# Folding the half-filled gathers of each image's last tile, with later dots and up sums and ring slots released by fours

## The edit

The last supertile of an image has six groups instead of eight. Its second tile keeps 64 tokens, but their queries are copied to partitions 64 to 127 as well; the lower 64 partitions fetch the rows of heads 0 to 3 and the upper 64 those of heads 4 to 7, and the up sum adds both halves with two matmuls. Dots and up sums stand one head later in the schedule. GpSimd waits for ring slots four rows at a time, and its loops over supertiles are written out. The stores of the output move one head later too.

```diff
-DOTS_LAG, UPS_LAG = 5, 6
+DOTS_LAG, UPS_LAG = 6, 7
+def folded(f):
+    return f % SUP == SUP - 1
+def groups(f):
+    return NPAIR - 2 if folded(f) else NPAIR
+def nth(f, j=0):
+    return f * NPAIR - 2 * (f // SUP) + j
...
+                def fold_tokens(f):
+                    sp.wait_ge(x2_ready, f + 1)
+                    settled(sp)
+                    sp.dma_start(x2n[TAIL:P, 1, :], x2n[0:TAIL, 1, :]).then_inc(x2_folded, 16)
...
-            def gather(f, first_f, last_rows):
-                for j in range(NPAIR):
-                    a = j // 4
+            def gather(f):
+                for j in range(groups(f)):
+                    a, n = j // 4, nth(f, j)
                     if j % 4 == 0:
                         pool.wait_ge(idx_ready, f * 2 + a + 1)
-                    if not (first_f and j < RING):
-                        pool.wait_ge(up_done, f * PER_UQ + (j - RING + 1) * PAIR // QUAD)
-                    settled(pool)
-                    rows = last_rows if a else P
                     for k in range(PAIR):
                         col = (j % 4) * PAIR + k
+                        if k % QUAD == 0:
+                            if n >= RING:
+                                pool.wait_ge(up_done, (n - RING) * PAIR // QUAD + k // QUAD + 1)
+                            settled(pool)
                         pool.indirect_dma_start(
-                            gat[0:rows, (j % RING) * PAIR + k, :], None, table,
-                            bass.IndirectOffsetOnAxis(ap=idx[a][0:rows, col:col + 1], axis=0),
-                        ).then_inc(rows_in[2 * (j % RING) + k // 8], 16)
+                            gat[:, (n % RING) * PAIR + k, :], None, table,
+                            bass.IndirectOffsetOnAxis(ap=idx[a][:, col:col + 1], axis=0),
+                        ).then_inc(rows_in[2 * (n % RING) + k // 8], 16)
...
-            gather(0, True, P)
-            with pool.Fori(1, SUP - 1) as s:
-                gather(s, False, P)
-            gather(SUP - 1, False, TAIL)
...
+            for f in range(G_ALL):
+                gather(f)
...
+                def slots(n, a):
+                    half = FH * TOPK // 2
+                    return ((0, TAIL, 0, half), (TAIL, P, half, 2 * half)) if folded(n) and a else ((0, P, 0, 2 * half),)
                 def table_rows(n, a):
...
+                    for p0, p1, c0, c1 in slots(n, a):
+                        last = dve.scalar_tensor_tensor(out=idx[a][p0:p1, 0:c1 - c0], in0=picked[p0:p1, 0, c0:c1], scalar=float(NE),
+                                                        in1=picked[p0:p1, 1, c0:c1], op0=ALU.mult, op1=ALU.add)
+                    last.then_inc(idx_ready, 1)
...
-                        pe.matmul(UP[:, :].rearrange("p (q d) -> p q d", q=QUAD), idf[:, :], gat[:, s0:s0 + QUAD, D:2 * D],
-                                  start=(u % 64 == 0), stop=(u % 64 == 64 - QUAD)).then_inc(up_done, 1)
+                        halves = ((0, TAIL), (TAIL, P)) if folded(f) and j >= 4 else ((0, P),)
+                        for p0, p1 in halves:
+                            last = pe.matmul(UP[0:p1 - p0, :].rearrange("p (q d) -> p q d", q=QUAD), idf[:, p0:p1],
+                                             gat[:, s0:s0 + QUAD, D:2 * D], start=(u % 64 == 0 and p0 == 0), stop=(final and p1 == P))
+                        last.then_inc(up_done, 1)
...
-                        if left and h == 2 and p == 3:
+                        if left and h == 3 and p == 3:
                             out_add(0, g - 2)
-                        if h == 6 and p == 3:
+                        if h == 7 and p == 3:
```

More of the change, by code:

```diff
@@ L458, in early_fusion @@
         x2_ready = sem("x2_ready")
+        x2_folded = sem("x2_folded")
         x2_turned = sem("x2_turned")
@@ L769, in supertile @@
                             .then_inc(hres_in, 16)
+                    if sel and h == 0 and folded(g - 1):
+                        fold_tokens(g - 1)
+                    if att and h == 0:
                         if fresh:
@@ L779, in supertile @@
                         place_queries(g + 1, h // 2 - 1)
-                    if left and h in (2, 6):
+                    if left and h in (3, 7):
                         store_out(h // 4)
@@ L944, in gexp @@
                 def gexp(j, f):
-                    act.wait_ge(z_ready, f * NPAIR + j + 1)
+                    act.wait_ge(z_ready, nth(f, j) + 1)
                     act.activation(ge[:, :], gz[:, 2, :], ACT.Exp, scale=-GELU_C).then_inc(e_ready, 1)
@@ L952, in scale_rows @@
                         if k == 0:
-                            act.wait_ge(val_ready, f * NPAIR + j + 1)
-                        row = gat[:, (j % RING) * PAIR + k, D:2 * D]
+                            act.wait_ge(val_ready, nth(f, j) + 1)
+                        row = gat[:, (nth(f, j) % RING) * PAIR + k, D:2 * D]
                         act.activation(row, row, ACT.Copy, scale=gv[:, j % 2, k:k + 1]).then_inc(row_scaled, 1)
@@ L977, in supertile @@
                     j, f = ups_of(h, g - 1)
-                    busy = sel if h >= UPS_LAG else left
+                    busy = (sel if h >= UPS_LAG else left) and j < groups(f)
                     done = 0
@@ L1163, in dot @@
                     if k % 8 == 0:
-                        dve.wait_ge(rows_in[2 * (j % RING) + k // 8], f * 256 + (j // RING + 1) * 128)
-                    row = gat[:, (j % RING) * PAIR + k, 0:D]
+                        dve.wait_ge(rows_in[2 * (nth(f, j) % RING) + k // 8], (nth(f, j) // RING + 1) * 128)
+                    row = gat[:, (nth(f, j) % RING) * PAIR + k, 0:D]
                     dve.tensor_tensor_reduce(row, x2c[:, j // 4, :], row, 1.0, 0.0, ALU.mult, ALU.add,
@@ L1188, in gelu_step @@
                     fill()
-                    dve.wait_ge(gelu_dve, f * NPAIR * GELU_DVE + k)
+                    dve.wait_ge(gelu_dve, nth(f) * GELU_DVE + k)
                 def gelu_arg(j, f):
@@ L1194, in gelu_arg @@
                     x = xd[:, j % 2, :]
-                    dve.wait_ge(dots_done, f * PER_UP + (j + 1) * PAIR)
+                    dve.wait_ge(dots_done, nth(f, j + 1) * PAIR)
                     if j or not zero(f):
-                        dve.wait_ge(val_ready, f * NPAIR + j)
+                        dve.wait_ge(val_ready, nth(f, j))
                     a, c0 = j // 4, (j % 4) * PAIR
@@ L1207, in gelu_val @@
                     k = j * GELU_DVE + 3
-                    dve.wait_ge(e_ready, f * NPAIR + j + 1)
+                    dve.wait_ge(e_ready, nth(f, j) + 1)
                     gelu_step(f, k + 1, dve.tensor_scalar(gz[:, 0, :], ge[:, :], 1.0, None, ALU.add))
@@ L1212, in gelu_val @@
                     if j > 1 or not zero(f):
-                        dve.wait_ge(row_scaled, f * PER_UP + (j - 1) * PAIR)
+                        dve.wait_ge(row_scaled, nth(f, j - 1) * PAIR)
                     dve.tensor_tensor(gv[:, j % 2, :], gz[:, 1, :], gz[:, 3, :], ALU.mult).then_inc(val_ready, 1)
                 def out_add(a, f):
-                    dve.wait_ge(up_done, f * PER_UQ + (a + 1) * 64 // QUAD)
+                    dve.wait_ge(up_done, nth(f, min(4 * a + 4, groups(f))) * PAIR // QUAD)
                     if not zero(f):
@@ L1386, in pick @@
                     kstep(dve.tensor_reduce(picked[:, c, :], o3, AX_X, ALU.add))
+                def slots(n, a):
+                    half = FH * TOPK // 2
+                    return ((0, TAIL, 0, half), (TAIL, P, half, 2 * half)) if folded(n) and a else ((0, P, 0, 2 * half),)
                 def table_rows(n, a):
-                    dve.scalar_tensor_tensor(out=idx[a][:, :], in0=picked[:, 0, :], scalar=float(NE),
-                                             in1=picked[:, 1, :], op0=ALU.mult, op1=ALU.add).then_inc(idx_ready, 1)
+                    for p0, p1, c0, c1 in slots(n, a):
+                        last = dve.scalar_tensor_tensor(out=idx[a][p0:p1, 0:c1 - c0], in0=picked[p0:p1, 0, c0:c1], scalar=float(NE),
+                                                        in1=picked[p0:p1, 1, c0:c1], op0=ALU.mult, op1=ALU.add)
+                    last.then_inc(idx_ready, 1)
                     dve.wait_ge(bexp_ready, n * 2 + a + 1)
@@ L1394, in table_rows @@
                     kstep(dve.reciprocal(wsum[:, :], wsum[:, :]))
-                    kstep(dve.tensor_tensor(wn[:, a, :].rearrange("p (h k) -> p h k", h=FH), wsm[:, 1, :, :],
-                                            wsum[:, :].unsqueeze(2).to_broadcast([P, FH, 8]), ALU.mult))
+                    for p0, p1, c0, c1 in slots(n, a):
+                        h0, h1 = c0 // TOPK, c1 // TOPK
+                        last = dve.tensor_tensor(wn[p0:p1, a, 0:c1 - c0].rearrange("p (h k) -> p h k", h=h1 - h0), wsm[p0:p1, 1, h0:h1, :],
+                                                 wsum[p0:p1, h0:h1].unsqueeze(2).to_broadcast([p1 - p0, h1 - h0, 8]), ALU.mult)
+                    kstep(last)
                     tk.end()
@@ L1408, in supertile @@
```

(23 more changed lines are left out.)

## What the kernel has to compute

```python
h = concat([tokens(x), txt], axis=1)                    # 4 x 3264 x 128
h = h + attention(layernorm(h))                         # 8 heads of 16
q = layernorm(h)
s, idx = top_k(sub_scores(q), 8)                        # two halves of 128 keys a head
best_s, best_pos = top_k(s[0][:, :, None] + s[1][:, None, :], 8)
indices = all_idx[best_pos]                             # 8 heads x 8 rows a token
w_down, w_up = w_down_embed[indices], w_up_embed[indices]
vals = gelu(einsum('nd,nhkd->nhk', q, w_down)) * softmax(best_s)
h = h + einsum('nhk,nhkd->nd', vals, w_up)
```

## Baseline

| | us |
|---|---|
| time, median of 3 (lowest, highest) | 8778.82 (8775.85, 8779.54) |
| profiled execution, its own time | 8793.32 |
| its span | 8791.5 |
| TensorE busy | 7739.1 (88%) |
| VectorE busy | 7503.7 (85%) |
| GpSimd busy | 6444.9 (73%) |
| ScalarE busy | 5558.3 (63%) |
| chain that ended last | POOL 59%, issue 21%, PE 10%, DVE 8% |

### Profiler output for the unedited kernel

How to read it: one execution, slowest core, us unless ns; L and a number is a source line. 1 busy time by engine, 2 the same in 40 slices (tenths; PEclk the granted TensorE clock), 3 DMA queues, 4 the chain that set the end, 5 groups by cost and what they waited for, 6 DMA issues and landing times.

```text
span 8791.5 us, 170644 instructions
## 1 busy us (share of the span) xinstructions
PE 7739.1 (88%) x48139; PEld 3329.6 (38%) x48139; DVE 7503.7 (85%) x36233; ACT 5558.3 (63%) x13872; POOL 6444.9 (73%) x6663
## 2 busy tenths in 40 slices
PE   8899998989999899998899989999998888888873
PEld 4343333333443333433443333433433333333331
DVE  5888888888988888888898888888898888888873
ACT  2666666666666666666666666666666666666652
POOL 2377777777777777777777777777777777777777
PEclk8999999999999999999999999999999999999986
DMA  4244444445434444444634444444553333333332
GB/s 101 68 122 117 117 118 116 118 118 140 116 112 118 116 120 116 118 118 117 151 100 117 118 117 117 118 117 116 135 126 93 111 110 111 110 111 110 110 106 81
DMA packets 578691, 1005.19 MB, mean 114 GB/s; under 512 B 240313, under 2 KB 359036, under 8 KB 577660
## 3 DMA queue, kind: packets, MB, share of 16 engines
q0 software_dynamic: 315392, 856.06, 34.2%
q1 hardware_dynamic: 262396, 138.57, 6.3%
HBM read 948.35 MB, written 45.71 MB: 113 GB/s over the span
## 4 chain that ended last, share of the span: by engine, by line
POOL 59%; issue 21%; PE 10%; DVE 8%; DMA 1%; ACT 0%; POOLq 0%; SPq 0%; DVEq 0%
POOL gathered L820 59%; DVE mxp L1232 3%; PE bank L1605 2%; PE bank L1730 2%; PE bank L1761 1%; PE bank L1630 1%; DVE gathered L1166 1%; DMA gathered<-in_table,idx 1%; PE bank L1649 1%; PE bank L1688 1%; PE bank L1518 1%; DVE shared L1348 0%; DVE shared L1343 0%; DVE xd L1166 0%; PE bank L1640 0%
## 5 line engine op out<-in xcount | busy, mean ns | idle before, releaser
L820 POOL DMA_INDIRECT gathered<-in_table,idx x6656 | 6400.5, 962 | 2329.7 <-issue 2018.4
L987 ACT ACTIVATE probs<-bank 128x512 f32<-128x512 f32 x5408 | 3168.5, 593 | 2060.5 <-PE bank L1761 2005.4
L1232 DVE TENSOR_REDUCE mxp<-bank 128x1 f32<-128x512 f32 (+1 forms) x5824 | 3467.0, 634 | 436.8 <-PE bank L1630 408.1
L1630 PE MATMUL bank<-key_stack,query_stack 96*128 96x512 bf16 (+1 forms) x5824 | 2042.1, 370 | 666.5 <-DVE mxp L1232 627.5
L955 ACT ACTIVATE gathered<-gathered,gv 128x128 f32<-128x128 f32 x6656 | 2356.4, 393 | 154.0 <-DVE gv L1214 140.4
L1166 DVE CUSTOM_DVE_ANT_0 gathered<-x2c,gathered 128x128 f32<-128x128 f32 x6656 | 1804.9, 279 | 481.0 <-DMA gathered<-in_table,idx 479.0
L1761 PE MATMUL bank<-query_stack,key_stack 128*128 128x256 bf16 x10816 | 2112.8, 279 | 1.7 <-ACT probs L987 1.6
L1605 PE MATMUL bank<-gathered,idf 128*128 128x512 f32 x3328 | 1926.1, 664 | 177.2 <-ACT gathered L955 176.0
L1730 PE MATMUL bank<-probs,values 128*32 128x256 f32 x21632 | 1899.6, 400 | 0.1
L1761 PEld LDWEIGHTS bank<-query_stack,key_stack 128*128 128x128 bf16 x10816 | 866.4, 101 | 1951.1 <-issue 1592.8
L1630 PEld LDWEIGHTS bank<-key_stack,query_stack 96*128 96x128 bf16 x5824 | 574.8, 99 | 1055.8 <-DVE mxp L1232 933.1
(11 more groups left out here) (161 smaller groups left out, 4663.7 us busy)
## 6 DMA issues: line engine op xcount, KB each, us to landing
gathered<-in_table,idx POOLq DMA_INDIRECT x6656
piece_slab<-in_x SPq DMA_DIRECT2D x36, 560.0 KB
query_stack<-q_parts SPq DMA_DIRECT2D x1248, 16.0 KB
key_stack<-key_cols SPq DMA_DIRECT2D x144, 84.0 KB
q_parts<-qparts SPq DMA_DIRECT2D x52, 192.0 KB
key_cols<-piece_parts SPq DMA_DIRECT2D x42, 168.0 KB
hres<-h_rows SPq DMA_DIRECT2D x52, 128.0 KB
out_rows<-ostage SPq DMA_DIRECT2D x104, 64.0 KB
```

The lines of the kernel that those rows point to most:

```text
L820: pool.indirect_dma_start(gat[0:rows, (j % RING) * PAIR + k, :], None, table, bass.IndirectOffsetOnAxis(ap=idx[a][0:rows, col:col + 1], ax ...
L987: act.activation(probs[:, n % 4, :], SCORES[n % 2][:, :], ACT.Exp, scale=E ** -0.5)\
L1232: dve.tensor_reduce(mxp[:, a, c:c + 1], ROWS[turn][:, 0:CW[c]], AX_X, ALU.max).then_inc(r_free, 1)
L1630: pe.matmul(ROWS[turn][:, 0:CW[c]], qst[0:SROWS, head, a * P:(a + 1) * P], kst[0:SROWS, head, c * CH:c * CH + CW[c]], start=True, stop=Tru ...
```

## Expected

GpSimd's queue of gathers was taken as the bound: 161 us for 128 gathers gone, less 45 us lost at the folds, makes 116 us; some 10 us of old index waits go too, giving about 8650 us, range 8615 to 8705.

## Timing with the edit

Change in run time: -1.3%.

| | before | after |
|---|---|---|
| time, median, us | 8777.33 (4 runs, 8770.75 to 8779.54) | 8663.03 (4 runs, 8661.97 to 8664.29) |
| ratio, 95% interval | | 0.9874 [0.9861, 0.9886] |
| span of the profiled execution, us | 8791.5 | 8660.7 |

The kernel became 114 us faster; 8650 us with a range of 8615 to 8705 us had been forecast. The profiled execution of before was 16 us longer than the median of its runs, so the two traces differ by 131 us. Its full gathers were a little slower throughout: 949 ns by the median and 963.3 on average, against 946 and 961.6 after, which over 6,400 of them makes 11 us.

What follows compares the result with a forecast made beforehand.

Steps and rivals of the forecast that it cites:

- GpSimd's queue is the bound: GpSimd, 327.8 to 8774.4 us: 6,656 gathers at 1.27 us each set the time; waits for indices and ring slots are small.
- 128 gathers of 1.26 us are 161 us: Last supertile of each image: folding leaves 32 instead of 64 half-filled gathers, each costing no less than a full one.
- 10 to 20 us are lost at each of the first three folds and nothing at the last: GpSimd waiting for the next indices behind each fold: 45 us taken off in all; no index is due behind the last.
- the old waits: GpSimd's index waits in the kernel before: some 10 us of them were expected to go as well.
- Later dots give about one head, 20 us, of lead: Attention schedule: dots one head later let it run up to about 20 us further ahead, covering part of 40 us.
- the attention's pace: Around the first image's end: attention already no faster than the gathers, so GpSimd, 40 us earlier, waits for VectorE's indices.
- The finer slot releases are worth at most 10 us: GpSimd's ring-slot waits: releasing slots more finely removes at most the 10.1 us of them in the kernel before.
- the way to a slower kernel: GpSimd's queue: 1,632 single releases at 0.15 us each add 245 us, about 8863 us; chance of slower 0.04.

## Afterwards

### Why the prediction was right

The main cause of the 114 us is the number of gathers. GpSimd issues them one behind the other, one every 1.27 us, from the first indices at 328 us to the end. Folding the half-filled last tiles of the four images takes 128 of 6,656 away, which is worth about 153 us, and 32 us of that come back as longer waits for indices behind the first three folds (50.3 us where there were 18.5). That no more comes back is due to the later dots: with the fold alone, at the old lags, the kernel gained only 39 us. The prediction said this, and its steps hold as follows.

*GpSimd's queue is the bound.* Shown, with the waits at the folds as the exception. When the attention's row maxima were taken over half the keys, VectorE had 1315 us less to do in the kernel before and the time fell by 39 us, of which 21 us are the first gather starting earlier. In the changed kernel the same cut took away 1310 us of VectorE's work and 39 us of the time. Nor is it the data: the queue moved 856.06 MB before and after.

*128 gathers of 1.26 us are 161 us.* Slightly too large. The prediction took half-filled gathers to cost no less than full ones, from a stretch of 160 gathers that mixed the two; but its 0.947 us each is already less than the 0.964 us of the stretch of full ones beside it (1267.47 / 1315). The 64 half-filled ones of the first image take 78.8 us (0.90 us each against 0.95 us, with the same 0.30 us gap), and the 32 that replace them 40.5 us: 38.3 us, or 153 us for the four images, not 161.

*10 to 20 us are lost at each of the first three folds and nothing at the last.* Right to within 1 us: 20.9, 18.4 and 10.8 us, 50 us together where 45 were put in. Of the waits of the kernel before all 18.5 us went, where some 10 were expected. The forecast's sum had 8 us too much for the gathers, 5 us too little for the folds and 8 us too little for the old waits; that these nearly cancel is luck, though each is small. The sum with the measured terms is 153 - 50 + 18.5 = 121 us, against 114 us by the medians (108 us against the runs of before beside the experiments) and 131 us between the two traces, where the full gathers of before were 1.7 ns slower on average, 11 us over 6,400 of them.

The same sum, 153 us less what the index waits behind the first rise by, can be set against the pairs of kernels of which only one has the fold:

| pair of kernels | those waits, us | sum, us | measured, us |
|---|---|---|---|
| before, and the fold at the old lags | 18.5, 128.1 | 43 | 39 |
| before, and the whole change | 18.5, 50.3 | 121 | 108 to 114 |
| before with later dots alone, and the whole change | 0.3, 50.3 | 103 | 98 to 104 |
| before, and the change with slots freed by whole groups | 18.5, 58.5 | 113 | 100 |
| before and the whole change, both with halved maxima | 0, 38.7 | 114 | 108 |
| the same, the change with the last group's dots a head later | 0, 25.7 | 127 | 119 |

It comes within 13 us of a gain that varies threefold, mostly on the high side; where those few us go stays open. (In the kernel before with halved maxima 66 ordinary gaps of 0.3 us carry the name of an index wait; they are counted as none.)

*Later dots give about one head, 20 us, of lead, which covers part of the 40 us by which GpSimd arrives earlier.* Right, and more hangs on it than the sentence says. Later dots alone bring 10 us (8761.1 against 8771.1 us), the fold at the old lags alone 39 us (8732.2 us), and both 114 us. At the old lags GpSimd waited 40.4, 40.7 and 28.9 us behind the three folds instead of 20.9, 18.4 and 10.8 us (in an execution 18 us above the median): a head is worth 18 to 22 us at each, and without it the first three folds give back nearly all that they save. What stays is about the fourth, 38 us. Without the fold there is hardly anything for the lag to gain, since only 18.5 us of waits stood there. Why the attention is late in the changed kernel is seen in its trace: ahead of the first fold, from 2060 to 2420 us, VectorE waits for no gathered row at all and runs at the attention's own pace.

*The reason given for the loss, the attention's pace, is only part of it.* With the maxima halved 38.7 of the 50.3 us of waits at the folds remained, and there VectorE did wait for rows. In VectorE's program the next supertile's indices come behind the dots of the last gathered group; with these dots moved one head later the waits fell to 25.3 us and the time from 8624 to 8613 us. This was run with halved maxima only. In the changed kernel itself VectorE waited for no rows ahead of the first two folds, so there the pace is the likely cause, but what the place of the dots costs in it was not measured. How the last 25 us divide stays open.

*The finer slot releases are worth at most 10 us, and cost nothing.* The gaps stayed at 0.30 us, so the way to a slower kernel (releases by fours, each holding the queue for 0.15 us) did not come; no run shows such a price, and the 245 us put on it counted all 1,632 releases, though 408 of them would stand there with releases by whole groups too. With slots freed by whole groups again the kernel took 8670.9 us, 8 us more, with an interval that overlaps that of the change. A gain of that size is possible and not shown.

### What to carry to other kernels

Where one queue's instructions set the time and each costs nearly the same however full it is, fill them: half-empty ones are the gain, and it is found by counting. Then ask what the queue runs into when it arrives earlier: work saved in one place is kept only as far as the producer of its next input is ahead. Here a burst saved 38 us and one head of lead, made by consuming the rows later, kept about 20 of them. The lead was worth 10 us by itself and the saving 39 us; together they were worth 114.

### What the runs showed of the hardware

An indirect DMA of 64 rows took 0.90 us of GpSimd and one of 128 rows 0.95 us, each with 0.30 us ahead of it; by these two points a row costs about 0.8 ns (an estimate, 0.05 us over 64 rows). A wait on a semaphore and an increment ahead of every fourth gather instead of every sixteenth left no longer gap: the issue time over its gathers is 1960.2 / 6434 = 0.305 us after and 2018.4 / 6615 = 0.305 us before.
